# Two relus in each long unit of a pair, none in the short ones

### What is the reference?

```python
def _attention(x, src, dist, bias, Wq, Wk, Wv, Wo, Wth, bth, Wto, bto):
    q = jnp.einsum('bfd,dnh->bfnh', x, Wq) * H ** (-0.5)
    k = jnp.einsum('btd,dnh->btnh', src, Wk)
    v = jnp.einsum('btd,dnh->btnh', src, Wv)
    hbias = jax.nn.relu(dist[..., None] @ Wth + bth)      # 32 hidden units
    qs_bias = (hbias @ Wto + bto)[..., 0]
    logits = jnp.einsum('btnh,bfnh->bnft', k, q)
    logits = logits + bias + qs_bias[:, None]
    w = jax.nn.softmax(logits, axis=-1)
    out = jnp.einsum('bnft,btnh->bfnh', w, v)
    return jnp.einsum('bfnh,nhd->bfd', out, Wo)
```

### What does the change do?

In step s, ScalarE before made relu u in unit u. Now unit 0 makes relu 0, the units with odd k make relus u and u + 1 (the last one only u), and the other units with even k make none. The number of relus, their buffers and their semaphores stay as they are.

```diff
+            def relus_in(p, k):
+                u = 4 * p + k
+                if k % 2 == 1:
+                    return [u, u + 1] if u + 1 < UNITS else [u]
+                return [u] if u == 0 else []
...
                     if s < STEPS - 1:
-                        bias_relu((s + 1) * HID + u, k % 2, dist[:, (s + 1) % 2], slice(0, 1))
+                        for i in relus_in(p, k):
+                            bias_relu((s + 1) * HID + i, i % 2, dist[:, (s + 1) % 2], slice(0, 1))
                     if turns:
                         unit_copy(s, u, (0, 1), p, k)
```

### What does the profiler show before the change?

One profiled execution on the slowest core, in us unless ns is written; L12 is line 12 of the kernel. 1 busy time (PEld: TensorE's weight loads), 2 busy tenths in 40 slices (PEclk: granted clock), 3 DMA queues, 4 the chain that ended last, 5 costly groups with the idle time before them and its releaser, 6 DMA issues.

```text
span 3714.4 us, 80918 instructions
## 1 busy us (share of the span) xinstructions
PE 3612.8 (97%) x32334; PEld 3366.4 (91%) x32334; DVE 3236.5 (87%) x5405; ACT 2843.2 (77%) x4496; POOL 1040.1 (28%) x1129
## 2 busy tenths in 40 slices
PE   5889999999999999999999999999999999999998
PEld 4779999999999999999999999999999999999975
DVE  6889989989898989989898999989899989987557
ACT  4668878888787878878787878878787878876543
POOL 1333232323232332323232232323222232321004
PEclk7779999999999999999999999999999999999999
DMA  7888888888777887888787887878788887874100
GB/s 187 165 163 170 151 155 161 158 156 162 155 151 157 157 159 154 161 157 160 155 153 156 159 159 153 165 153 163 156 152 158 158 160 152 156 136 90 40 14 6
DMA packets 236214, 541.67 MB, mean 146 GB/s; under 512 B 27840, under 2 KB 89792, under 8 KB 235840
## 3 DMA queue, kind: packets, MB, share of 16 engines
q0 software_dynamic: 151776, 432.06, 64.6%
q1 hardware_dynamic: 84064, 104.44, 9.5%
HBM read 99.15 MB, written 5.24 MB: 28 GB/s over the span
## 4 chain that ended last, share of the span: by engine, by line
PE 43%; ACT 7%; issue 1%; DVE 0%; POOL 0%; POOLq 0%; ACTq 0%; DVEq 0%
PE banks L670 14%; PE banks L705 11%; PE banks L494 10%; ACT probT L890 3%; PE banks L657 3%; ACT prob L879 2%; ACT relu L836 2%; PE banks L624 2%; PE banks L651 2%; PE banks L759 1%; ACT value L900 1%; PE banks L629 0%; PE banks L636 0%; PE banks L678 0%; DVE dist L989 0%
## 5 line engine op out<-in xcount | busy, mean ns | idle before, releaser
L448 POOL DMA_DIRECT2D sums<-relu x1024 | 918.9, 941 | 2321.5 <-DVE relu L1012 1408.2
L890 ACT ACTIVATE probT<-banks 128x512 f32<-128x512 f32 (+1 forms) x2048 | 940.3, 516 | 638.0 <-PE banks L494 637.7
L670 PE MATMUL banks<-ctxT,qk_sb 128*128 128x400 f32 (+1 forms) x6144 | 1251.1, 352 | 0.8 <-issue 0.7
L670 PEld LDWEIGHTS banks<-ctxT,qk_sb 128*128 128x128 f32 x6144 | 1091.7, 189 | 4.5 <-issue 2.3
L494 PE MATMUL banks<-ident,prob 128*128 128x128 f32 (+1 forms) x6848 | 955.6, 279 | 18.1 <-ACT product L864 7.8
L1007 DVE SCALAR_TENSOR_TENSOR sums<-relu,slope,sums 128x1601 f32<-128x1601 f32 x497 | 932.6, 1877 | 0.0
L1240 DVE CUSTOM_DVE_ANT_0 prob<-banks,sums 128x1200 f32<-128x1200 f32 x512 | 719.2, 1405 | 202.8 <-PE banks L670 113.3
L494 PEld LDWEIGHTS banks<-ident,prob 128*128 128x128 f32 (+1 forms) x6848 | 786.8, 142 | 114.5 <-issue 43.9
L879 ACT ACTIVATE prob<-prob,nm 128x1601 f32<-128x1601 f32 x512 | 840.0, 1641 | 45.4 <-DVE nm L1240 42.8
L836 ACT ACTIVATE relu<-dist,neg_knot 128x1601 f32<-128x1601 f32 x512 | 841.1, 1644 | 43.1 <-DVE sums L1007 32.5
L705 PE MATMUL banks<-probT,value 128*64 128x128 f32 (+1 forms) x13312 | 783.6, 274 | 3.1 <-DVE xcur L1197 2.8
(11 more groups left out here) (158 smaller groups left out, 1988.5 us busy)
## 6 DMA issues: line engine op xcount, KB each, us to landing
sums<-relu POOLq DMA_DIRECT2D x512, 400.5 KB, 5.5
sums<-relu POOLq DMA_DIRECT2D x512, 400.0 KB, 4.3
dist<-in_fside SPq DMA_DIRECT2D x16, 1601.0 KB, 9.8
wpair<-products SPq DMA_DIRECT2D x128, 128.0 KB, 2.8
maskb<-in_mask SPq DMA_DIRECT2D x16, 800.5 KB, 7.5
ctxT_in<-in_ctxT SPq DMA_DIRECT2D x16, 800.5 KB, 6.1
wpair<-in_wv SPq DMA_DIRECT2D x128, 64.0 KB, 3.4
wo<-in_wo SPq DMA_DIRECT2D x256, 32.0 KB, 3.0
```

The source lines that it names most:

```text
L448: nc.gpsimd.dma_start(sums[:, parity, BY_DMA, lo:hi], buf[:, lo:hi], accum_op=ALU.add).then_inc(added[i], 16)
L670: last = mat(psum[:, 3 * c + i, 0:z - a], qk_sb[:, parity, qp, k % 2, (k // 2) * P:(k // 2 + 1) * P].bitcast(F32R), ctxT[:, s % 2, cp, a:z ...
L890: last = fun(probT[0:m, (u - 1) % 2, ts[0]:ts[-1] + 1, :], psum[0:m, 4 + g % 2, 0:len(ts) * P].rearrange("p (t q) -> p t q", q=P), ACT.Copy)
```

### How fast was the old version?

| | |
|---|---|
| median of three runs | 3714.69 us (3711.61 to 3716.58) |
| the profiled execution, and its span | 3716.2 us, 3714.4 us |
| granted TensorE clock, mean | 0.981 |
| TensorE busy | 3612.8 us, 97% |
| VectorE busy | 3236.5 us, 87% |
| ScalarE busy | 2843.2 us, 77% |
| ScalarE relus (L836), x512 | 841.1 us, 1644 ns each |
| ScalarE copies of turned tiles (L890), x2048 | 940.3 us, 516 ns each |
| share of the chain of waits: TensorE, ScalarE | 43%, 7% |

### What happened to the run time?

Faster: a run takes 0.73% less time than it did.

The changed kernel takes 3686.86 us (median of four runs, 3685.41 to 3687.26); the kernel before, in the same comparison, 3714.38 us. The ratio is 0.9927, with a 95% interval from 0.9916 to 0.9939: 27.5 us faster.

The account below looks back on a forecast made before the run. TensorE, busy 97% of the span, was taken to bound the loop. 75 pairs times 0.36 us gave 27 us, less 2 to 3 us: 3714.7 - 25 = 3690 us, between 3679 and 3707 us.

Parts of the forecast that it names:

- The size of the delay: First unit of a pair: TensorE loses 0.36 us where ScalarE is behind, 12.72 against 12.36 us without relus.
- How often: 90 of 119 pairs lose time; about 15, one each step, keep their first relu, so 75 pairs gain.
- The deduction: 2 to 3 us taken off the gain for VectorE, busy 87%, and the late copies of long units.
- the gross gain: Saving in the first units before anything is taken off: 75 pairs times 0.36 us, 27 us.
- The other side: Long units: doubled relus delay copies 0.11 us a pair, short units gain nothing: 13 us, 3728 us; chance of slower 0.04.

### Why was the prediction right?

The prediction was 3690 us, in a range from 3679 to 3707 us; the kernel takes 3686.86 us against 3714.38 us before.

**The main cause.** In the first unit of a pair ScalarE had a value copy and a relu of 1.65 us ahead of the copies that free the PSUM banks for TensorE's next turns. The copies came 0.71 us late and TensorE lost 0.35 us, in six of the eight pairs of a step. The change takes that relu out of the first unit in all pairs of a step but one, and saves 27.5 us. With the relu of the first unit moved alone the kernel took 3689.96 us; with that of the third unit moved alone 3712.46 us, against 3713.17 us before. With a relu that nobody uses put back in the same place of the changed kernel it took 3712.33 us, against 3712.25 us before. It is the time ahead of the copies, not who needs the relu.

**The size of the delay.** I compared a middle step (12.72 us between two value products) with the last step, which has no relus and took 12.58 us, or 12.36 us without the two turns that it makes more, and got 0.36 us. The changed kernel takes 12.36 us there, and so do other pairs of the last step of the kernel before, as they stand. This step was right, and it carried the forecast, since TensorE's busy share of 97% says nothing of it.

**How often.** I took 90 pairs from TensorE's waits for the copies (55 in about 73 pairs), less 15 that keep a relu in their first unit: 75. The trace bears this out pair by pair: the waits stood in the same six pairs of each step, and the changed kernel gains 0.35 us in five of them, 26 us over 15 steps. It gains 0.13 us in one pair more of each step, 2 us, which the count by waits had missed. That is the pair whose last-step stretch I had read: its two more turns, 0.22 us, give ScalarE time, so that of 0.35 us it lost only 0.13 us.

**The deduction.** I took off 2 to 3 us for VectorE and late copies. The rows show 0.07 us a step in the second half of one pair, 1 us in all. This term was too large, the missed pair made the gross gain too small, and so the forecast gain was 25 us against the measured 27.5 us.

**The other side.** It was that the doubled relus outlast the gap of the long units, at 0.11 us in every pair, with VectorE in ScalarE's place in the short ones. The 1.53 us gap that I took for it was the shortest of the long units that got a second relu; in the other pairs they had 1.76 to 2.72 us. So the copies of the second units start 3.68 us after the value product in both kernels. The one exception from 900 to 2800 us is the second unit that starts at 2015.76 us, with 2019.68 - 2015.76 = 3.92 us, 0.23 us late, twice what I had allowed for. TensorE doesn't feel it: the second half of that pair takes 12.98 us in both, since TensorE has a product of 1.03 us between its two groups of turns. Still, the margin is small, 0.2 to 0.5 us of idle time in the second units of the other pairs and about 0.36 us of lateness that TensorE bears. With a spare relu put behind the copies of the first unit of the changed kernel, ScalarE came into the second unit about 1.1 us later, its copies were 0.57 us late, TensorE waited for them, and the kernel took 3721.81 us. The mechanism was real; its condition was not met. VectorE did take ScalarE's place, but only ahead of the exponential, which waited for VectorE's maximum 128 times instead of 55 (59.5 against 23.0 us, from 900 to 2800 us); the distances between TensorE's value products show no loss by it.

**What I didn't expect.** With the real relu only put behind the copies, in its own unit, the kernel before went from 3713.17 to 3737.24 us: VectorE, busy 87%, waited about 1.2 us for it in seven of eight pairs. TensorE then waited longer for VectorE, and not for ScalarE. I had forecast 3682 to 3690 us: I had reckoned with a wait of about 1 us, but had taken it to cost nearly nothing. The exponential came about 1.2 us later in this kernel too. That its lateness had no part in the loss is argued from these waits; no run shows it alone.

**Is there more?** With ScalarE's 480 relus of the loop cut to 64 columns, 583 us less work for it, the kernel took 3685.97 us. The change got nearly all that this work cost.

The Trainium skill ("Perfetto Trace Analysis", section "Identifying the Most-Contended Engine") says that the matmul busy share is no good measure of TensorE's headroom and names the busy share of the weight loads as one to use. The traces agree: PE stayed at 97%, while weight loads went from 3366.4 of 3714.4 us (90.6%) to 3359.1 of 3683.6 us (91.2%), 0.6 points for a gain of 0.7% in time.

### What carries over to other kernels?

Before moving work off an engine, find the piece of its queue that others wait for and ask what stands ahead of it in the same queue: 583 us less of ScalarE work gained 27 us, and moving 105 relus away from that point, with no work less, 23 us alone and 27.5 us together with the third units' relus. A late piece costs only what exceeds the margin of the engine that waits for it, here 0.71 us late less 0.36 us. When the bounding engine looks 96 or 97% busy in every version, measure the distance between two equal pieces of its work, and find a stretch of the same trace in which the suspected cause is absent; the difference is the price, if the two stretches hold the same work. A new place is free only if every consumer keeps its margin: put behind the copies, the same relu made the kernel 24 us slower than it was with the relu ahead of them.

### What did the runs show of the hardware?

A delay of TensorE can be hardly visible as idle time. Here the 0.35 us showed up as 0.08 us idle, 0.17 us of lost overlap with the product ahead, and 0.10 us in a longer piece (0.81 against 0.71 us); over the run, by the modelled ends of the matmuls, 27.9 us less "busy" for the same 32,334 of them.

TensorE bore about 0.36 us of lateness of the copies without loss: 0.71 us late cost 0.35 us, 0.57 us late 0.22 us, 0.5 us late 0.13 us, and 0.27 us late nothing.

Relus back to back overlap a little. One of 128 by 1,601 takes 1.64 us in the mean, two in a row 3.14 to 3.19 us, most often 3.15 us, so about 0.13 us less than two alone. The same overlap is seen between a relu and a copy ahead of it (in the changed kernel a copy from 2016.16 for 0.59 us, the relu from 2016.64, 0.11 us before its end). The Trainium skill ("ScalarE: Activation LUTs", section "What ACT_TABLE_LOAD costs") gives about 280 ns + 0.833 ns a column for an activation with a pointer bias, by estimate 1.61 us here, and an overlap of about 93 ns back to back; the trace agrees within 2% for the first and shows more for the second, about 0.13 us.
